# Expert tiles multiplied on VectorE first, odd ones finished there and even ones on GpSimd, with the first row maxima woven into the chunk stage

## The chip, the cores and the metric

The kernel runs on one core of a Trainium2 chip. Its time is the device time in microseconds (us) of one execution; several executions are timed, and their median is given.

## What is computed

One layer of a small language model, for 2 sequences of 2048 tokens with 64 channels, in float32: a hashed embedding; a causal linear attention of 8 heads; and a layer with softmax attention (4 query heads, 2 key heads of 16 channels) and 8 experts. The last part matters here:

```python
h = h + _L0_attn_ref(_layernorm(h), Q, E)                 # chunk stage
...                                                       # softmax attention: x = x + y @ wo.T
weights = ...                                             # softmax over 8 experts, top 2, renormalised
for e in range(NE):
    hh = silu(flat @ w1[e].T) * (flat @ w3[e].T)
    out = out + weights[:, e:e + 1] * (hh @ w2[e].T)
return x + out
```

## The kernel before

The program has one instruction stream for each engine, written by hand, with semaphores between them; each stream is executed in its order. The 4096 tokens are 8 blocks of 512 (4 tiles of 128). There are three stages.

**Chunk stage** (0 to about 165 us). A loop over the 8 blocks gathers the embedding rows, computes the linear attention of the block (`queries`, `omega`, `first_states`, `second_states`, `from_chunk`, `output`, `turn_output`) and, one block later, normalises its result and makes the rotated queries and keys of the softmax attention (`turn_h`, `qk_products`, `v_products` on TensorE; `post_add`, `post_mean`, `post_center`, `post_input`, `post_rotate`, `rest_of_high`, `rest_of_middle` on VectorE). The queries and keys are split into three bfloat16 parts, written to DRAM and read back in 12 copies (`spread_parts` on SyncE). The last block's turn comes in the attention stage, as the `last_...` events of its first ten steps.

**Attention stage** (about 165 to 451 us). 80 steps, one for each block of 512 queries and 128 keys, with four `score` products, four exponentials on ScalarE and four `weigh` products. Ahead of a block, 280 *units* find the maximum of each row: `max_units` on TensorE makes scores in a PSUM bank, and `maxima` on VectorE reduces them (one reduction a unit). Block 0 has 11 units, block 1 has 27. When a block's units are done, VectorE splits the maxima into three parts (`m3_ok`), `row` turns them on TensorE, and ScalarE copies them and issues three DMAs into `Qs`; a block's first score waits for these (`m_in`). Eight units of block 1 (`EARLY`) come ahead of step 0; `plan_units` deals out the others over the steps, and all of block 1's must be in step 0.

**Expert stage** (about 451 us to the end). 88 tiles q, 11 of 128 hidden rows for each block of tokens. For a tile TensorE makes two products of 64x512 in two PSUM banks (`gates`), ScalarE takes the silu of the first into `sg` (2 buffers), GpSimd multiplies it by the experts' shares into `sgs` (2 buffers), VectorE multiplies that by the second product into `hh` (4 buffers), and TensorE multiplies by w2 and adds up in the lower half of bank 6 for even tiles of a block and in the upper half for odd ones (`down`). Three pairs of banks are in use (`GATES`): `gates(q)` waits until VectorE has finished tile q-3. TensorE issues the gates of two tiles and then the `down` products of the two tiles before. Beside the tiles there are events on each engine, listed by tile in `TILE_EVENTS`: the end of the attention for blocks 6 and 7 (`norm`, `y_turn`, `y_product`, `y_sum`, `x_norm`), the router (`x_turn`, `x_product`, `top_...`), the shares (`spread`, `turn`) and the output of a block (`finish`).

`dve.drain()` makes VectorE wait for its own writes. A tile is called even or odd by its number q. The functions that the change touches:

Of the kernel before, what the change touches and what calls it, by code (L numbers as in the profile page):

```python
# [13 lines left out]
P = 128  # L14
C = 64
# [45 lines left out]
def program(nc, ids, table, hash_w, lq, le, le2, ln1, ln2, wqk, wrot, wv, wo, wr, w1, w3, w2, cos, sin, out):  # L61
    with ExitStack() as ctx:
# [96 lines left out]
        sg, sgs, hh = pexp[:, 0, 0:2, :], pexp[:, 0, 2:4, :], pexp[:, 1, :, :]  # L159
        SLOTS = NH  # L160
# [3 lines left out]
        masks_ok = sem("masks_ok")  # L164
# [32 lines left out]
        gu_ps, sg_ok, sgs_ok, hh_ok, w2_done = sem("gu_ps"), sem("sg_ok"), sem("sgs_ok"), sem("hh_ok"), sem("w2_done")  # L197
# [19 lines left out]
        EARLY = 8  # L217
# [54 lines left out]
        def plan_banks():  # L272
# [33 lines left out]
        LAST_BLOCK_EVENTS = [("last_input", {"dve": 0}), ("last_turn", {"pe": 1, "act": 2}),  # L306
                             ("last_qk", {"pe": 3, "dve": 4}), ("last_rotated", {"pe": 4, "dve": 5}), ("last_high", {"act": 6, "dve": 7}),
                             ("last_v", {"pe": 5, "act": 6}), ("last_middle", {"act": 8, "dve": 9})]
# [68 lines left out]
        beside("norm", 7, pe=1, dve=0)  # L377
        for i, turn_at, product_at in ((6, 3, 4), (7, 6, 8)):
            beside("y_turn", i, pe=turn_at, act=turn_at)
            beside("y_product", i, pe=product_at)  # L380
            beside("y_sum", i, dve=product_at - 1)
            beside("root", i, pool=product_at)
            beside("x_norm", i, dve=product_at + 2)
# [10 lines left out]
        for n in range(1, NBLK):  # L394
            beside("finish", n - 1, pe=n * NKT + FINISH_AT, dve=n * NKT + FINISH_AT - 1)
# [49 lines left out]
        def _(pool):  # L445
# [67 lines left out]
            does = {"x_norm": x_norm, "root": root}  # L513

            for found in EVENTS["pool"]:
# [13 lines left out]
        def _(act):  # L529
# [97 lines left out]
            post_roots(NBLK - 1)  # L627

            def row(j):
# [3 lines left out]
                wait(act, m_in, at(j, 0, 48))  # L633
# [76 lines left out]
        def _(dve):  # L710
# [160 lines left out]
            def post_rotate(n):  # L871
# [6 lines left out]
                rotated_sum(n)  # L878

            def last_rotate(i):  # L880
# [3 lines left out]
                dve.wait_ge(cs_in, at(n, 32, 32))  # L884
                rotate_part(n, i, 6)
                if i:
                    dve.drain()
                    rotated_sum(n)
# [11 lines left out]

            prep_embed(0)
            prep_norm(0)
            for n in range(NBLK):
                states(n)
                if n > 1:
                    rest_of_high(n - 2)
                if n:
                    post_add(n - 1)
                    post_mean(n - 1)
                    post_center(n - 1)  # L910
                omega_mask(n, 0)
                if n > 1:
                    rest_of_middle(n - 2)
                if n:
                    post_input(n - 1)
                omega_mask(n, 1)
                if n + 1 < NBLK:
                    prep_embed(n + 1)
                    prep_norm(n + 1)
                if n:  # L920
# [624 lines left out]
```

## Time and profile before

| | us |
|---|---|
| median of 3 runs | 624.43 (624.06 to 626.44) |
| the profiled execution | 624.18 |
| its span, from the first to the last instruction | 622.4 |
| outside of the span | 1.78 |
| TensorE busy | 538.9 (87% of the span) |
| VectorE busy | 414.1 |
| ScalarE busy | 305.6 |
| GpSimd busy | 228.9 |

The profile is of one execution. PE is TensorE's matrix products, PEld its weight loads, DVE is VectorE, ACT ScalarE, POOL GpSimd, SPq and ACTq the DMA queues of SyncE and ScalarE. "PE busy" is modelled, so a PE that waits between two products may still count as busy; where it waits is better seen in the starts of its weight loads. The granted clock is a share of 2.4 GHz.

### The profile page before, as it was taken

What the parts mean: (1) busy time and instruction counts of PE and PEld (TensorE: products, weight loads), DVE (VectorE), ACT (ScalarE), POOL (GpSimd) and SP (SyncE); (2) the same over time, 40 slices, a digit from 0 to 9 for tenths busy, and PEclk for the clock granted to TensorE, in tenths of its full rate; (3) what the DMA queues carried; (4) which work ended last, traced back from release to release, by engine and by line L of the source; (5) the groups of instructions that cost most, each with busy time, mean ns of one, the idle gap of its engine ahead of it and who ended that gap; (6) DMA issues with size and microseconds to landing.
All of it is one profiled execution on the core that took longest, in us unless ns stands there. A gap on an engine that the chain in (4) does not pass through costs nothing.

```text
span 622.4 us, 10708 instructions
## 1 busy us (share of the span) xinstructions
PE 538.9 (87%) x3640; PEld 224.1 (36%) x3640; DVE 414.1 (67%) x802; ACT 305.6 (49%) x630; POOL 228.9 (37%) x236
## 2 busy tenths in 40 slices
PE   0289998998767979898999999999899989999996
PEld 0145555555322323243334333344333322332331
DVE  6457888888587879887886766865146458444443
ACT  2045555555312435555765776867643343434432
POOL 6776777740000000101010010010166655687774
PEclk9999999999956989899999999999999999999999
DMA  3410333333210001000000000000000000000000
GB/s 74 95 19 13 96 92 88 97 88 84 83 41 1 2 1 52 8 1 2 1 2 1 2 1 2 2 2 1 2 0 2 9 1 9 9 9 9 6 4 17
DMA packets 18791, 15.98 MB, mean 26 GB/s; under 512 B 10161, under 2 KB 15025, under 8 KB 18737
## 3 DMA queue, kind: packets, MB, share of 16 engines
q1 hardware_dynamic: 14896, 13.05, 7.6%
q0 software_dynamic: 3072, 2.14, 2.4%
q8 instruction: 30, 0.49, 0.3%
q10 hardware_dynamic: 768, 0.10, 0.1%
q14 instruction: 25, 0.20, 0.1%
HBM read 11.77 MB, written 3.41 MB: 24 GB/s over the span
## 4 chain that ended last, share of the span: by engine, by line
issue 56%; PE 20%; POOL 18%; DVE 3%; POOLq 2%; ACT 1%; DVEq 0%; ACTq 0%
PE ps L1447 11%; POOL emb L467 10%; PE ps L1460 7%; POOL embw L462 5%; POOL pexp L524 1%; DVE pexp L1108 1%; POOLq L505 1%; POOL rr L509 1%; PE ps L1467 1%; POOL h_all L511 1%; PE ps L1372 0%; ACT pexp L703 0%; PE ps L1382 0%; DVE tk L1039 0%; ACT hT L697 0%
## 5 line engine op out<-in xcount | busy, mean ns | idle before, releaser
L685 ACT ACTIVATE pexp<-ps 128x512 f32<-128x512 f32 (+3 forms) x320 | 155.8, 537 | 110.2 <-PE ps L1309 53.8
L934 DVE TENSOR_REDUCE mxc<-ps 128x1 f32<-128x512 f32 (+3 forms) x280 | 173.9, 670 | 53.3 <-PE ps L1278 34.5
L1278 PE MATMUL ps<-Ks,Qs 96*128 96x512 bf16 (+3 forms) x320 | 108.9, 368 | 16.2 <-DVE mxc L934 13.4
L1309 PE MATMUL ps<-Qs,Ks 99*128 99x512 bf16 (+3 forms) x320 | 108.5, 356 | 5.1 <-ACT pexp L685 3.7
L1108 DVE TENSOR_TENSOR pexp<-pexp,ps 128x512 f32<-128x512 f32 x88 | 60.5, 687 | 77.3 <-POOL pexp L524 54.3
L499 POOL TENSOR_SCALAR var<-var 128x4 f32<-128x4 f32 x8 | 1.5, 193 | 292.3 <-DVE var L979 292.3
L703 ACT ACTIVATE pexp<-ps 128x512 f32<-128x512 f32 x88 | 52.3, 597 | 89.6 <-PE ps L1447 86.3
L1447 PE MATMUL ps<-products,w 64*128 64x512 f32 x352 | 93.8, 631 | 2.0 <-DVE pexp L1108 2.0
L1324 PE MATMUL ps<-pexp,Vn 128*32 128x512 f32 (+3 forms) x640 | 77.6, 558 | 1.2 <-ACT hT L643 0.7
L467 POOL DMA_INDIRECT emb<-table,rows x64 | 63.4, 990 | 19.5 <-issue 19.5
L524 POOL TENSOR_TENSOR pexp<-pexp,rp 128x512 f32<-128x512 f32 x44 | 55.6, 1274 | 36.1 <-ACT pexp L703 27.1
L1460 PE MATMUL ps<-pexp,w2S 128*64 128x512 f32 x176 | 59.2, 616 | 4.4 <-DVE pexp L1108 3.3
L524 POOL TENSOR_TENSOR pexp<-pexp,share 128x512 f32<-128x512 f32 x44 | 55.0, 1271 | 17.0 <-ACT pexp L703 15.4
L1278 PEld LDWEIGHTS ps<-Ks,Qs 96*128 96x128 bf16 x320 | 31.8, 101 | 75.4 <-issue 60.0
L1309 PEld LDWEIGHTS ps<-Qs,Ks 99*128 99x128 bf16 x320 | 31.6, 99 | 55.7 <-ACT pexp L685 37.5
L1447 PEld LDWEIGHTS ps<-products,w 64*128 64x128 f32 x352 | 27.8, 185 | 51.8 <-issue 32.0
L462 POOL DMA_INDIRECT embw<-hash_w,rows x32 | 31.7, 991 | 13.9 <-issue 12.9
L1120 PE MATMUL ps<-ident,rr 128*128 128x128 f32 x32 | 5.7, 304 | 29.2 <-DVE rr L790 29.2
L1460 PEld LDWEIGHTS ps<-pexp,w2S 128*64 128x64 f32 x176 | 12.5, 135 | 46.1 <-issue 23.5
L1312 PE MATMUL ps<-neg_s_gt_t,identb 128*128 128x128 bf16 x128 | 27.2, 224 | 0.0
L1280 PE MATMUL ps<-neg_t_lt_s,identb 128*128 128x128 bf16 x128 | 26.4, 231 | 0.0
L837 DVE TENSOR_TENSOR pexp<-ps,keep 128x1024 f32<-128x1024 f32 x16 | 19.6, 1225 | 6.7 <-PE ps L1160 5.7
(182 smaller groups left out, 609.6 us busy)
## 6 DMA issues: line engine op xcount, KB each, us to landing
Qs<-qk_parts SPq DMA_DIRECT2D x48, 64.0 KB
qk_parts<-qkp SPq DMA_DIRECT2D x8, 288.0 KB, 2.5
csb<-cos SPq DMA_DIRECT2D x8, 192.0 KB, 2.8
csb<-sin SPq DMA_DIRECT2D x8, 192.0 KB, 2.9
Ks<-qk_parts SPq DMA_DIRECT2D x48, 32.0 KB
emb<-table,rows POOLq DMA_INDIRECT x64
out<-fin SPq DMA_DIRECT2D x8, 128.0 KB, 1.9
w<-w SPq DMA_DIRECT2D x2, 352.0 KB, 5.4
```

The costliest lines, as they stand in the source:

```text
L462: pool.indirect_dma_start(embw[:, n % RING, t, :], None, hash_w, bass.IndirectOffsetOnAxis(ap=rows[:, n * TPB + t, 2:3], axis=0)).then_inc ...
L467: pool.indirect_dma_start(emb[:, n % RING, t, h, :], None, table, bass.IndirectOffsetOnAxis(ap=rows[:, n * TPB + t, h:h + 1], axis=0)).the ...
L524: tt(sgs[:, q % 2, :], sg[:, q % 2, :], share_tiles[n], ALU.mult).then_inc(sgs_ok, 1)
L685: a.activation(pexp[:, g % 2, h, off:], score_bank(g, h)[:, off:], ACT.Exp, scale=float(HD) ** -0.5).then_inc(exp_ok, 1)
L703: a.activation(sg[:, q % 2, :], bank[2 * (q % GATES)], ACT.Silu).then_inc(sg_ok, 1)
L934: v.tensor_reduce(mxc[:, h:h + together, t, c], unit_bank(u)[:, 0:together * w].rearrange("p (h s) -> p h s", s=w), AX, ALU.max).then_inc( ...
L1108: v.tensor_tensor(hh[:, q % SLOTS, :], sgs[:, q % 2, :], bank[2 * (q % GATES) + 1], ALU.mult).then_inc(hh_ok, 1)
L1278: last_mm = mm(dst, Qs[0:KSC, BLOCKS[j], h + i, t * P:(t + 1) * P], Ks[0:KSC, j // BPS * BPS + c, (h + i) // 2, 0:w], start=True, stop=(c ...
L1309: last = mm(dst[:, off:], Ks[:, i // BPS * BPS + s // TPB, h // 2, s % TPB * P:(s % TPB + 1) * P], Qs[:, BLOCKS[i], h, off:], start=True, ...
L1324: last = mm(bank[7][h * VW:(h + 1) * VW, off:], Vn[:, i // BPS * (T // P) + s, h // 2 * VW:(h // 2 + 1) * VW], pexp[:, g % 2, h, off:], st ...
L1447: last = mm(bank[2 * (q % GATES) + k], w13[half, j * P:(j + 1) * P], xT[half, q // NKT, :], start=True, stop=True)
L1460: mm(bank[6][j % 2 * C:(j % 2 + 1) * C, :], w2S[:, j, :], hh[:, q % SLOTS, :], start=(j < 2), stop=(j >= NKT - 2)).then_inc(w2_done, 1)
```

## The change

It has these parts:

- **Experts.** VectorE multiplies silu by the second product at once, into `hu` (3 buffers, in the memory of the embedding ring), and this frees the PSUM banks (`gates` waits on `hu_ok`). The product with the shares comes after it: GpSimd makes it for even tiles, VectorE for odd ones, into one of 6 buffers. `down` products go in pairs of one block, later than before, and the eleventh tile's is split into two of 256 columns, one in each half of the bank.
- **First maxima.** Of block 0's 11 units, 8 move ahead of the end of the chunk stage (`FROM_CHUNKS`): two after `qk_products(6)`, two after `v_products(6)`, two after the last `from_chunk`, two after the last `output`. `EARLY` becomes 12.
- **Work moved from VectorE to GpSimd:** the sum, the first rest and the second rest of block 6's and block 7's queries and keys, and the normalisation of block 7 (`last_input`, with a power in place of ScalarE's root and VectorE's reciprocal).
- **`row`** issues one DMA in place of three.
- Some events beside the tiles are one tile later on VectorE.

```diff
-        sg, sgs, hh = pexp[:, 0, 0:2, :], pexp[:, 0, 2:4, :], pexp[:, 1, :, :]
-        SLOTS = NH
+        sg = pexp[:, 0, 0:2, :]
+        hu = emb[:, :, :, :, :].rearrange("p r t s c -> p r (t s c)")
+        hh_tiles = [pexp[:, 1, s, :] for s in range(NH)] + [pexp[:, 0, s, :] for s in (2, 3)]
+        HU, SLOTS = RING, len(hh_tiles)
...
-        EARLY = 8
+        EARLY = 12
+        FROM_CHUNKS = (2, 4, 6, 8)
...
-                give(u, (6, 7, 4, 5)[u % 4] if u < U_END[0] else (3, 4, 5)[u % 3])
+                give(u, u % 2 if u < FROM_CHUNKS[2] else u % 4 if u < U_END[0] else (3, 4, 5)[u % 3])
...
+            def last_input(n):
+                block = slice(n * TPB, (n + 1) * TPB)
+                pool.wait_ge(squared, at(n))
...
+                tt(hn[:, :, :].rearrange("p t (s c) -> p t s c", s=2), xc[:, :, :].unsqueeze(2).to_broadcast([P, TPB, 2, C]),
+                   st[:, 6, :].unsqueeze(2).unsqueeze(3).to_broadcast([P, TPB, 2, C]), ALU.mult).then_inc(hn_ok, 1)
+                tt(x_all[:, block, :], xc[:, :, :], bcast(st[:, 5, :], C), ALU.mult).then_inc(last_x_ok, 1)
...
+            last_sum(NBLK - 2)
+            last_high(NBLK - 2)
+            last_middle(NBLK - 2)
...
-                pool.wait_ge(sg_ok, at(q))
-                pool.wait_ge(shares_ok, at(n))
-                wait(pool, hh_ok, at(q - 2))
-                tt(sgs[:, q % 2, :], sg[:, q % 2, :], share_tiles[n], ALU.mult).then_inc(sgs_ok, 1)
+                if q % 2 == 0:
+                    pool.wait_ge(hu_ok, at(q))
+                    pool.wait_ge(shares_ok, at(n))
+                    wait(pool, w2_done, at(q - SLOTS))
+                    tt(hh_tiles[q % SLOTS], hu[:, q % HU, :], share_tiles[n], ALU.mult).then_inc(hh_ok[0], 1)
...
-                for g in range(3):
-                    act.dma_start(Qs[KSC + g:KSC + g + 1, BLOCKS[j], :, :].rearrange("p h (i t) -> p (h i) t", t=P),
-                                  mrow[g * NH * TPB:(g + 1) * NH * TPB, :]).then_inc(m_in, 16)
+                act.dma_start(Qs[KSC:KROWS, BLOCKS[j], :, :].rearrange("g h (i t) -> g (h i) t", t=P),
+                              mrow[:, :]).then_inc(m_in, 16)
...
-                wait(act, sgs_ok, at(q - 2))
+                wait(act, hu_ok, at(q - 2))
                 a.activation(sg[:, q % 2, :], bank[2 * (q % GATES)], ACT.Silu).then_inc(sg_ok, 1)
-                if j == 2 and n:
+                if n and j == 3 - n % 2:
                     finish_copy(n - 1)
...
+                else:
+                    maxima(0, FROM_CHUNKS[0])
                 if n:
                     post_rotate(n - 1)
-            rest_of_high(NBLK - 2)
+            maxima(FROM_CHUNKS[0], FROM_CHUNKS[2])
             post_add(NBLK - 1)
             post_mean(NBLK - 1)
-            post_center(NBLK - 1)
...
-            maxima(0, 3)
-            rest_of_middle(NBLK - 2)
-            maxima(3, U_END[0])
+            maxima(FROM_CHUNKS[2], FROM_CHUNKS[3])
+            maxima(FROM_CHUNKS[3], U_END[0])
             maxima(U_END[0], U_END[0] + EARLY)
...
-                dve.wait_ge(sgs_ok, at(q))
-                wait(dve, w2_done, at(q - SLOTS))
-                v.tensor_tensor(hh[:, q % SLOTS, :], sgs[:, q % 2, :], bank[2 * (q % GATES) + 1], ALU.mult).then_inc(hh_ok, 1)
+                dve.wait_ge(sg_ok, at(q))
+                if q % 2 and q >= HU:
+                    dve.wait_ge(hh_ok[0], at((q - HU) // 2))
+                v.tensor_tensor(hu[:, q % HU, :], sg[:, q % 2, :], bank[2 * (q % GATES) + 1], ALU.mult).then_inc(hu_ok, 1)
+                if q % 2:
+                    dve.drain()
+                    dve.wait_ge(shares_ok, at(q // NKT))
+                    wait(dve, w2_done, at(q - SLOTS))
+                    v.tensor_tensor(hh_tiles[q % SLOTS], hu[:, q % HU, :], share_tiles[q // NKT], ALU.mult).then_inc(hh_ok[1], 1)
+                    dve.drain()
...
+                if n == NBLK - 1:
+                    pe.wait_ge(consts_ok, at(0))
+                    pe.wait_ge(om_ok, at(n, 2, 2))
+                    max_units(0, FROM_CHUNKS[0])
                 first_states(n, 1)
...
+            max_units(FROM_CHUNKS[1], FROM_CHUNKS[2])
             output(NBLK - 1)
+            max_units(FROM_CHUNKS[2], FROM_CHUNKS[3])
             turn_output(NBLK - 1)
...
-                wait(pe, hh_ok, at(q - GATES))
+                wait(pe, hu_ok, at(q - GATES))
...
+                if j < NKT - 1:
+                    last = mm(half, w2S[:, j, :], hh_tiles[q % SLOTS], start=(j < 2), stop=False)
+                else:
+                    for k in range(2):
+                        part = slice(k * BLK // 2, (k + 1) * BLK // 2)
+                        last = mm(bank[6][HALF[k], part], w2S[:, j, :], hh_tiles[q % SLOTS][:, part], start=False, stop=True)
...
+            DOWNS = [[n * NKT + j for j in range(k, min(k + 2, NKT))] for n in range(NBLK) for k in range(0, NKT, 2)]
...
+                while DOWNS[done][-1] < first - 1:
+                    for q in DOWNS[done]:
+                        down(q)
+                    done += 1
```

## Rows read from the trace of the kernel before

**Rows 1.** Waits in the expert stage: in all, times, longest (us).

```profile
DVE pexp L1108 <- POOL pexp L524: 54.3, 51, 6.9
...
PEld ps L1460 <- DVE pexp L1108: 22.5, 24, 2.4
```

**Rows 2.** Stretches: length, busy PE, PEld, DVE, ACT, POOL, granted clock, DMA.

```profile
175.00:180.00 5.00, 4.46 (x16) 1.43 (x15) 4.39 (x8) 1.55 (x2) 0.00 (x0) 0.50 0.29 75
...
350.00:400.00 50.00, 47.25 (x321) 17.47 (x317) 35.62 (x73) 35.40 (x73) 2.93 (x4) 1.00 0.01 1
...
451.40:476.00 24.60, 23.32 (x97) 7.54 (x90) 12.59 (x21) 10.18 (x17) 16.73 (x16) 1.00 0.00 1
...
500.30:523.50 23.20, 19.35 (x68) 5.21 (x66) 16.31 (x32) 9.22 (x14) 12.69 (x11) 1.00 0.03 7
...
539.50:613.70 74.20, 73.70 (x291) 22.56 (x289) 34.73 (x54) 28.93 (x49) 56.80 (x47) 1.00 0.03 8
```

**Rows 3.** Timeline from chunks to attention: start, duration, engine, line, operation, idle before.

```profile
162.22 1.95 PE L1201 MATMUL ps<-products,leS 128*64 128x256 f32 x16 [1.16 <-ACT products L576]
...
164.65 0.44 PE L1208 MATMUL ps<-ident,oT 128*128 128x128 f32 x2 [0.48 <-ACT oT L571]
...
174.50 0.18 DVE L952 TENSOR_TENSOR m<-mneg,m 128x16 bf16<-128x16 f32 x1
...
175.37 1.90 ACTq L637 DMA_DIRECT2D Qs<-mrow  x3
...
180.84 0.61 PE L1309 MATMUL ps<-Qs,Ks 99*128 99x512 bf16 x1 [1.32 <-DMA Qs<-mrow]
...
182.02 5.29 DVE L934 TENSOR_REDUCE mxc<-ps 128x1 f32<-128x512 f32 x9 [1.44 <-PE ps L1278]
...
188.60 5.81 DVE L934 TENSOR_REDUCE mxc<-ps 128x1 f32<-128x384 f32 x10
...
195.34 0.17 DVE L952 TENSOR_TENSOR m<-mneg,m 128x16 bf16<-128x16 f32 x1
```

**Rows 4.** Timeline of the expert stage, same columns: weight loads, a silu, GpSimd products.

```profile
454.18 3.72 POOL L524 TENSOR_TENSOR pexp<-pexp,rp 128x512 f32<-128x512 f32 x3 [6.39 <-ACT pexp L703]
...
572.72 0.30 PEld L1447 LDWEIGHTS ps<-products,w 64*128 64x128 f32 x4 [0.81 <-issue]
...
573.89 0.60 ACT L703 ACTIVATE pexp<-ps 128x512 f32<-128x512 f32 x1 [1.47 <-PE ps L1447]
574.57 2.50 POOL L524 TENSOR_TENSOR pexp<-pexp,share 128x512 f32<-128x512 f32 x2 [0.80 <-DVE pexp L1108]
574.63 0.20 PEld L1460 LDWEIGHTS ps<-pexp,w2S 128*64 128x64 f32 x4 [0.76 <-DVE pexp L1108]
575.64 0.30 PEld L1447 LDWEIGHTS ps<-products,w 64*128 64x128 f32 x4 [0.81 <-issue]
...
603.09 0.20 PEld L1460 LDWEIGHTS ps<-pexp,w2S 128*64 128x64 f32 x4 [0.76 <-issue]
...
604.95 0.30 PEld L1447 LDWEIGHTS ps<-products,w 64*128 64x128 f32 x4 [0.81 <-DVE pexp L1108]
...
607.65 0.20 PEld L1460 LDWEIGHTS ps<-pexp,w2S 128*64 128x64 f32 x4 [0.76 <-issue]
```

**Rows 5.** Single lines (ns least/median/most), then timelines: VectorE beside GpSimd.

```profile
L1108 DVE TENSOR_TENSOR pexp<-pexp,ps x88: 674/687/690, 455.5 to 616.0; 128x512 f32<-128x512 f32 x88
...
L868 DVE TENSOR_TENSOR rp<-rp x8: 687/688/690, 61.7 to 217.6; 96x512 f32<-96x512 f32 x8
...
443.54 0.42 DVE L977 TENSOR_TENSOR sq<-x_all 128x256 f32<-128x256 f32 x1
...
461.02 1.27 POOL L524 TENSOR_TENSOR pexp<-pexp,rp 128x512 f32<-128x512 f32 x1 [1.61 <-ACT pexp L703]
...
461.49 1.07 DVE L977 TENSOR_TENSOR sq<-x_all 128x256 f32<-128x256 f32 x1
```

**Rows 6.** Timeline of the end of the expert stage: its last copy.

```profile
617.87 0.60 ACT L697 ACTIVATE hT<-ps 128x512 f32<-128x512 f32 x1 [3.48 <-PE ps L1460]
```

More of the change, by code:

```diff
@@ L375, in beside @@
                 TILE_EVENTS[engine][g].append((name, i))
-        beside("norm", 7, pe=1, dve=0)
+        beside("norm", 7, pe=1, dve=1)
         for i, turn_at, product_at in ((6, 3, 4), (7, 6, 8)):
@@ L394, in program @@
         for n in range(1, NBLK):
-            beside("finish", n - 1, pe=n * NKT + FINISH_AT, dve=n * NKT + FINISH_AT - 1)
+            beside("finish", n - 1, pe=n * NKT + FINISH_AT, dve=n * NKT + FINISH_AT)
         @block.sync
@@ L899, in rest_of_middle @@
                 dve.drain()
[L901 to L920, printed above, removed]
-                    post_rotate(n - 1)
-            rest_of_high(NBLK - 2)
-            post_add(NBLK - 1)
-            post_mean(NBLK - 1)
-            post_center(NBLK - 1)
             def maxima(first, last):
@@ L953, in maxima @@
                     dve.drain()
-            maxima(0, 3)
-            rest_of_middle(NBLK - 2)
-            maxima(3, U_END[0])
+            prep_embed(0)
+            prep_norm(0)
+            for n in range(NBLK):
+                states(n)
+                if n > 1:
+                    rest_of_high(n - 2)
+                if n:
+                    post_add(n - 1)
+                    post_mean(n - 1)
+                    post_center(n - 1)
+                omega_mask(n, 0)
+                if n > 1:
+                    rest_of_middle(n - 2)
+                if n:
+                    post_input(n - 1)
+                omega_mask(n, 1)
+                if n + 1 < NBLK:
+                    prep_embed(n + 1)
+                    prep_norm(n + 1)
+                else:
+                    maxima(0, FROM_CHUNKS[0])
+                if n:
+                    post_rotate(n - 1)
+            maxima(FROM_CHUNKS[0], FROM_CHUNKS[2])
+            post_add(NBLK - 1)
+            post_mean(NBLK - 1)
+            maxima(FROM_CHUNKS[2], FROM_CHUNKS[3])
+            maxima(FROM_CHUNKS[3], U_END[0])
             maxima(U_END[0], U_END[0] + EARLY)
@@ L1225, in v_products, with bank_read, max_units @@
                 last.then_inc(v_ps, 1)
+            def bank_read(user):
+                if user:
+                    kind, k = user
+                    pe.wait_ge(mx_ok if kind == "unit" else exp_ok, at(k))
+            def max_units(first, last):
+                for u in range(first, last):
+                    j, t, h, together, c = UNITS[u]
+                    k = REACH[j]
+                    w = BLK if c < k else (t + 1) * P
+                    pe.wait_ge(qk_in, at(BLOCKS[j], 12 * 16, 12 * 16))
+                    bank_read(UNIT_WAIT[u])
+                    for i in range(together):
+                        dst = unit_bank(u)[:, i * w:(i + 1) * w]
+                        last_mm = mm(dst, Qs[0:KSC, BLOCKS[j], h + i, t * P:(t + 1) * P], Ks[0:KSC, j // BPS * BPS + c, (h + i) // 2, 0:w], start=True, stop=(c < k))
+                        if c == k:
+                            last_mm = mm(dst[:, t * P:(t + 1) * P], identb[:, :], neg_t_lt_s[:, :], start=False, stop=True)
+                    last_mm.then_inc(mx_ps, 1)
             pe.wait_ge(masks_ok, at(0))
@@ L1256, in _ @@
                     chunk_sums(n + 1)
+            max_units(FROM_CHUNKS[1], FROM_CHUNKS[2])
             output(NBLK - 1)
+            max_units(FROM_CHUNKS[2], FROM_CHUNKS[3])
             turn_output(NBLK - 1)
[L1259 to L1281 removed]
+            max_units(FROM_CHUNKS[3], U_END[0])
             reader = {}
@@ L1459, in down @@
                         pe.wait_ge(eT_ok, at(n - 1))
-                mm(bank[6][j % 2 * C:(j % 2 + 1) * C, :], w2S[:, j, :], hh[:, q % SLOTS, :],
-                   start=(j < 2), stop=(j >= NKT - 2)).then_inc(w2_done, 1)
+                half = bank[6][j % 2 * C:(j % 2 + 1) * C, :]
+                if j < NKT - 1:
[4 more added lines that the diff above has]
+                        last = mm(bank[6][HALF[k], part], w2S[:, j, :], hh_tiles[q % SLOTS][:, part], start=False, stop=True)
+                last.then_inc(w2_done, 1)
             def finish(n):
@@ L1476, in _ @@
                 gates(first + 1)
-                ready = first - (first > 0 and (first - 1) % NKT == 0)
-                for q in range(downs, ready):
+                while DOWNS[done][-1] < first - 1:
+                    for q in DOWNS[done]:
+                        down(q)
+                    done += 1
+                events(TILE_EVENTS["pe"][first + 1])
+            for together in DOWNS[done:]:
+                for q in together:
                     down(q)
-                downs = ready
-                events(TILE_EVENTS["pe"][first + 1])
-            for q in range(downs, NBLK * NKT):
-                down(q)
             finish(NBLK - 1)
```

82 lines of the change are left out of this document (41 added, 41 removed).

## The prediction

> **What bounds the kernel now.** I read the page first, then the waits of the expert stage, then its timeline, then the same for the turn from chunks to attention. The three stages have different limits.
>
> In the expert stage the reader is to see a chain through four engines. VectorE waits 54.3 us for GpSimd, and the weight loads of TensorE's `down` wait 22.5 us for VectorE [rows 1]. How much of that is lost shows in an undisturbed round of two tiles: gates at 572.72, `down` pair at 574.63, next gates at 575.64, so 1.91 + 1.01 = 2.92 us [rows 4]. In 23 rounds from 539.5 to 613.7 TensorE passes for busy 73.70 of 74.20 us [rows 2]. Its own need is 23 x 1.91 = 43.9 for gates; 19 pairs and 2 single `down` at 1.01 and 2 triples at 1.86 (603.09 to 604.95) make 24.9; 4 `finish` add 0.79 each (604.95 to 607.65 is 2.70 in place of 1.91) [rows 4]. Sum 72.0, so only 2.2 us of that stretch are waits. More waits lie in the first half.
>
> In the attention stage TensorE is busy 47.25 of 50 us between 350 and 400 [rows 2], so what is won before it stays won. Its start is bound otherwise: VectorE reduces units without a pause (5.29 us for 9, 5.81 for 10, so 0.585 each), the first score comes at 180.84 after a wait for the DMA, and block 1's maxima are ready only at 195.34 + 0.17 = 195.51 [rows 3].
>
> **First maxima and `EARLY`.** Before: `turn_output` at 164.65, eleven units, block 0's maxima ready at 174.68, three DMA issues from 175.37 on, first score at 180.84 [rows 3]. After, six units stand in TensorE's stream ahead of the last `output` and two behind it. The price for `turn_output` lies between nothing and VectorE's pace, 6 x 0.585 = 3.5 us; I take 2, as `output` waits 1.16 us today [rows 3] and the units fall partly into such gaps. VectorE then adds and sums block 7 (two operations like the 0.42 us one of 256 columns [rows 5], 1.0 with gaps) and has 5 units left, 3.0 us: 166.7 + 0.4 + 1.0 + 3.0 = 171.1. The split into three parts takes 195.51 - 194.41 = 1.1 [rows 3], so 172.2, which is 2.5 earlier.
>
> The single DMA then goes out at about 172.9 (0.7 behind, as 174.68 to 175.37). At the old 5.47 us from first issue to first score it would land by 178.4. But 12 units now stand ahead of that score. TensorE has three banks for them, so it gets to the last one when VectorE has read nine: 173.0 + 9 x 0.6 = 178.4, and the score starts near 179.2, only 1.6 us earlier, but with 4 units less behind it. VectorE has 27 units of block 1 from 173.0: 27 x 0.585 = 15.8. Between 187.31 and 188.60 it stood in block 7's normalisation [rows 3], 1.3 us that GpSimd now does while it is idle (0.00 busy from 175 to 180 [rows 2]); its five or so operations at up to 1.27 us each end near 177, and the product that needs them is in step 1, near 190. So 173.0 + 15.8 + 1.1 = 189.9; I allow 1 us for the first score between the units: 191.0, a gain of 4.5. Its bounds: 5.6 without that 1 us, and 2.9 (1.6 + 1.3) if TensorE, at a granted clock of 0.50 from 175 to 180 [rows 2], can't feed the units faster than today.
>
> **The rest of the moved work.** Block 6's and 7's sum and two rests leave VectorE: 0.69 us each [rows 5], replaced by GpSimd products of 1.27. Block 6's lie beside the first units, block 7's in steps 5 to 9; behind them wait ScalarE's two copies of parts, and behind these SyncE's queue with the copies through DRAM, which blocks 7 and 6 need only as fifth and sixth in the order. Cost nothing; without this cover it would be 3 x 0.6 us. `row` issues one DMA in place of three, 1.3 us less of ScalarE's 1.90 [rows 3], ahead of exponentials. Together I take 0.5, bounds 0 and 2.
>
> Turn and attention: 4.5 + 0.5 = **5.0 us** faster, bounds 2.9 and 7.6.
>
> **Experts, an undisturbed round.** Count from the start of an even tile's gates. Its silu starts at 1.17 and takes 0.60, GpSimd today starts 0.08 after that [rows 4]; I use 0.08 for each handover. So silu 1.17 to 1.77, `hu` on VectorE (0.69 [rows 5]) 1.85 to 2.54, GpSimd's product 2.62 to 3.89. The odd tile, 0.96 later: silu 2.13 to 2.73, `hu` 2.81 to 3.50, its product on VectorE from 3.58. That one reads two operands in SBUF, and here a row speaks against the change: such an operation of 256 columns takes 0.42 us alone, but 1.07 beside GpSimd's 1.27, ending at 462.56 where GpSimd ended at 462.29 [rows 5]. It was held until GpSimd ended, and 0.27 of its 0.42 came after. So the odd product starts in effect at 3.89 and ends 0.69 - 0.15 later, at 4.43: 0.85 us in place of 0.69. `hu` isn't held: its form, SBUF and PSUM, has a most of 0.690 in 88 [rows 5], with GpSimd busy 56.80 of 74.20 us [rows 2]. The next `hu` can start at 2.92 + 1.85 = 4.77, so VectorE has 0.34 us to spare in a round and TensorE sets the pace. Gates of tile q need `hu` of q-3: spare 3.88 - 2.54 = 1.34, which absorbs a `finish`. The `down` pairs come a round later and wait for nothing.
>
> The Trainium skill, SBUF — State Buffer, section "SBUF: two separate sides", says that VectorE and GpSimd share one port pair under an exclusive lock: a VectorE operation with two SBUF inputs fully blocks until the GpSimd instruction ends. By that rule the odd product would end a full 0.69 after GpSimd, at 4.58, still ahead of 4.77; where VectorE sets the pace (11 odd tiles) it would cost 11 x 0.15 = 1.7 us more than by the row, 612.6 in all.
>
> 539.5 to the end of the gates: gates 43.9, 21 pairs 21.2, 4 split tiles, 4 `finish` 3.2. Two 256-column products in opposite halves have a row: 16 records in 1.95 [rows 3], so 0.49 for the split tile's four, in place of 1.01. Sum 43.9 + 21.2 + 2.0 + 3.2 = 70.3 against 74.2; I take 3.7, bounds 1.5 (the split alone, 3 x 0.5) and 3.9.
>
> **500.3 to 523.5** (the top-two router on VectorE): VectorE is busy 16.31 us in 32 instructions [rows 2]. Five odd products add 4.3, 37 gaps of 0.08 make 3.0: 23.6 against 23.2 today. I take no gain; bounds 2 worse (each odd product waiting a whole 1.27) and 4.3 better (they hide in waits).
>
> **451.4 to 476.0**: six pairs of gates 11.5, four pairs of `down` 4.0, six events at 0.79 4.7: 20.2 of 24.6, so at most 4.4. VectorE: 12.59 [rows 2] + 6 x 0.85 + 27 x 0.08 = 19.9, from about 2.8 on, when the first silu is there (GpSimd's start at 454.18 [rows 4]): 22.7, a gain of 1.9. Tile 12's gates need `hu` of tile 9 alone, so it is nearer the first: 3.5.
>
> The two stretches between have no waits: 0.5 for split tiles. **The end**: the last gates end at about 613.7, the last copy starts at 617.87 [rows 6], 4.2 later. After, counted from the end of the last gates (2.0 in the round above), GpSimd's last product ends at 1.9 and VectorE's at 2.4; the pair of `down` it frees runs to 3.0, the split tile to 3.5, the copy starts at 3.6: 0.6.
>
> Experts: 3.5 + 0 + 0.5 + 3.7 + 0.6 = **8.3 us**, bounds 1.9 - 2 + 0.3 + 1.5 + 0 = 1.7 and 4.4 + 4.3 + 1 + 3.9 + 0.6 = 14.2.
>
> **Sum.** 624.18 for the profiled execution (622.4 span and 1.78 around it) - 5.0 - 8.3 = 610.9. The median, 624.43, is 0.25 above it; I forecast **611.0**, its own range by likely errors 607 to 614.5.
>
> **Rivals.**
> - *VectorE's odd products hide altogether*: the router stretch gains its 4.3, the first one 4.4, the turn 6: 624.2 - 6 - 13.7 = 604.5. For it: 54.3 us of waits that fall away; against it: 16.31 busy of 23.2. 0.17.
> - *The woven units win nothing*: TensorE runs them at the half clock, `turn_output` is late by the whole 3.5 and the first score stays at 180.84; only the 1.3 remains: 624.2 - 1.3 - 8.3 = 614.6. For it: clock 0.50. 0.13.
> - *VectorE becomes the bound of all rounds*: handovers of 0.17 and an odd product that waits for GpSimd in full: 0.69 + 0.17 + 1.27 + 0.17 + 0.69 + 0.17 = 3.16 a round; the last stretch is 23 x 3.16 + 4 x 0.95 = 76.5, 2.3 worse, the router 2.5 worse, the first still 1.9 better and 1.1 from the rest: 624.2 - 5 + 1.8 = 621.0. 0.09.
> - *Slower*: GpSimd's product also holds `hu` of the odd tile. Then a round is 0.69 + 0.08 + 1.27 + 0.08 + 0.69 + 0.08 + 0.69 = 3.58; the last stretch 86.1, 11.9 worse, the router some 3 worse: 624.2 - 5 + 15 = 634. It decides from about 3.35 a round. Against it: the most of 0.690. 0.03.
> - *No change*: the stalls only move to the `down` products, whose hidden operand comes through GpSimd as before; about 624. 0.03. For it: TensorE passes for busy in 73.70 of 74.20.
>
> **How the numbers follow.** The forecast's own case has 0.55. 604 to 617 takes in it, the first two rivals and most of the bounds; it leaves out the last three. Within 0.5% (3.1 us, about what a measurement of this kernel can tell from no change) lie half of the third rival and the last one. Faster 0.90, same 0.06, slower 0.04.
>
> **What would show it.** First score near 179, block 1's maxima near 191; rounds of 2.92 in the last stretch with no weight load waiting for VectorE; the odd product near 0.85 us with `hu` at 0.69; 500 to 523 as long as before, VectorE busy nearly throughout; last copy 3.6 behind the gates. I am wrong if VectorE's odd product takes over 1.1 us or `hu` grows, or if the first score comes later than 180.

## The result

The changed kernel takes 603.29 us in the median of four executions (599.3 to 605.58), the kernel before 624.24 (622.89 to 626.44): ratio 0.9654, interval 0.9586 to 0.9723. The forecast of 611.0 had the sign and the larger part of the gain; the time lies below the range of 604 to 617. In a second group of runs the changed kernel gave 601.14 (599.34 to 604.56), ratio 0.9631 (0.9589 to 0.9673).

The profiled execution took 601.06 (span 599.0). Against the span of 622.4 before, the gain stands in two places: 13.1 us by the first expert gates (451.46 before, 438.39 after) and 10.4 us behind them. I had forecast 5.0 and 8.3.

From chunks to attention, the timeline of the changed kernel (start, duration, engine, line, operation, idle before), beside [rows 3]:

```profile
148.29 0.44 PE L1248 MATMUL ps<-ident,oT 128*128 128x128 f32 x2
...
165.34 0.44 PE L1248 MATMUL ps<-ident,oT 128*128 128x128 f32 x2
...
170.72 0.18 DVE L959 TENSOR_TENSOR m<-mneg,m 128x16 bf16<-128x16 f32 x1
...
171.65 1.33 ACTq L672 DMA_DIRECT2D Qs<-mrow  x1
...
178.12 0.63 PE L1356 MATMUL ps<-Qs,Ks 99*128 99x512 bf16 x1
...
189.37 0.17 DVE L959 TENSOR_TENSOR m<-mneg,m 128x16 bf16<-128x16 f32 x1
```

`turn_output` is late by 0.7 us, block 0's maxima are ready 3.8 earlier (174.50 before), the first score 2.7 (180.84), block 1's maxima 6.0 (195.34). The first line is block 6's `turn_output`, ahead of all woven units (the first is at 156.65); before, it came at 148.89. So 0.6 us of each number stood there already. Counted from it, the last `turn_output` is 1.3 us late and block 1's maxima are 5.4 earlier.

An undisturbed round of the experts, same view; before, gates at 572.72 and 575.64 [rows 4]:

```profile
573.01 0.30 PEld L1492 LDWEIGHTS ps<-products,w 64*128 64x128 f32 x4 [0.81 <-issue]
...
573.17 1.29 POOL L561 TENSOR_TENSOR pexp<-emb,share 128x512 f32<-128x512 f32 x1 [1.48 <-PE ps L1507]
...
573.85 1.16 DVE L1147 TENSOR_TENSOR pexp<-emb,share 128x512 f32<-128x512 f32 x1 [0.16 <-issue]
...
574.93 0.20 PEld L1507 LDWEIGHTS ps<-pexp,w2S 128*64 128x64 f32 x4 [0.76 <-POOL pexp L561]
...
575.93 0.30 PEld L1492 LDWEIGHTS ps<-products,w 64*128 64x128 f32 x4 [0.81 <-DVE emb L1142]
```

The round is still 2.92 us, as TensorE's own work makes it. What changed is that nearly all rounds are like this one, which the stretches show (length, busy PE, PEld, DVE, ACT, POOL, granted clock, DMA); beside [rows 2]:

```profile
438.40:459.90 21.50, 19.73 (x88) 6.76 (x84) 16.57 (x24) 9.60 (x16) 8.36 (x9) 1.00 0.00 0
...
483.80:506.00 22.20, 17.39 (x66) 4.83 (x64) 16.84 (x36) 9.12 (x14) 6.10 (x5) 0.92 0.03 6
...
521.70:590.30 68.60, 68.60 (x298) 22.26 (x296) 55.95 (x76) 28.91 (x49) 29.37 (x23) 1.00 0.04 8
```

The last row is the work of tiles 42 to 87, cut off 0.55 us ahead of the end of the last gates (590.85), so the same work takes 69.1 us in place of 74.2. TensorE passes for busy all through it. GpSimd is busy 29 us there in place of 57, VectorE 56 in place of 35.

The costliest of the changed instructions (groups of the stretch from 440 to 594 us: count, busy us and mean ns, idle time before):

```profile
L1142 DVE TENSOR_TENSOR emb<-pexp,ps 128x512 f32<-128x512 f32 x88 | 59.2, 686 | 25.1 <-ACT pexp L738 19.9 <-issue 3.6 <-PE ps L1492 1.2
...
L1147 DVE TENSOR_TENSOR pexp<-emb,share 128x512 f32<-128x512 f32 x22 | 21.9, 995 | 3.5 <-issue 3.2 <-PE ps L1511 0.3
L1147 DVE TENSOR_TENSOR pexp<-emb,rp 128x512 f32<-128x512 f32 x22 | 19.5, 885 | 3.3 <-issue 2.9 <-PE ps L1507 0.2
```

`hu` (L1142) kept its 0.69 us with GpSimd beside it; the odd product (L1147) took 0.94 in the mean of 44, from 0.69 to 1.23, and 1.16 in the round shown.

### The profile page after: what moved, and what is told of

The parts are those of the page before. It is cut to its first block, busy times and chain, and to the rows that moved or that the text cites. A ratio compares the mean times of both kernels' runs of the same rounds, so it can differ in the third digit from the quotient of the medians.

```text
span 599.0 us, 10807 instructions
## 1 busy us (share of the span) xinstructions
PE 525.4 (88%) x3656; PEld 223.9 (37%) x3656; DVE 445.3 (74%) x836; ACT 305.5 (51%) x628; POOL 186.3 (31%) x205
## 4 chain that ended last, share of the span: by engine, by line
PE 63%; DVE 13%; POOL 9%; issue 8%; ACT 3%; DVEq 2%; DMA 1%; POOLq 0%; SPq 0%; ACTq 0%
PE ps L1492 11%; PE ps L1371 10%; PE ps L1356 9%; PE ps L1284 9%; PE ps L1507 5%; POOL emb L470 5%; DVE mxc L941 5%; POOL embw L465 3%; PE ps L1183 2%; PE ps L1241 2%; PE ps L1232 1%; DVE pexp L872 1%; PE ps L1419 1%; PE ps L1286 1%; PE ps L1359 1%
## 5 line engine op out<-in xcount | busy, mean ns | idle before, releaser
L1142 DVE TENSOR_TENSOR emb<-pexp,ps 128x512 f32<-128x512 f32 x88 | 59.2, 686 | 25.1 <-ACT pexp L738 19.9
L1371 PE MATMUL ps<-pexp,Vn 128*32 128x512 f32 (+3 forms) x640 | 76.4, 550 | 1.3 <-ACT hT L678 0.7
L561 POOL TENSOR_TENSOR pexp<-emb,rp 128x512 f32<-128x512 f32 x22 | 28.7, 1304 | 57.8 <-DVE emb L1142 54.6
L1507 PE MATMUL ps<-pexp,w2S 128*64 128x512 f32 x160 | 44.8, 627 | 1.6 <-ACT hT L732 1.4
L561 POOL TENSOR_TENSOR pexp<-emb,share 128x512 f32<-128x512 f32 x22 | 28.3, 1288 | 38.8 <-DVE emb L1142 32.6
L613 ACT ACTIVATE products<-ps 128x1024 f32<-128x1024 f32 x16 | 16.4, 1024 | 16.2 <-PE ps L1232 16.2
L1147 DVE TENSOR_TENSOR pexp<-emb,share 128x512 f32<-128x512 f32 x22 | 21.9, 995 | 3.5 <-issue 3.2
```

Of the source, the lines that this page charges most:

```text
L561: tt(hh_tiles[q % SLOTS], hu[:, q % HU, :], share_tiles[n], ALU.mult).then_inc(hh_ok[0], 1)
L1142: v.tensor_tensor(hu[:, q % HU, :], sg[:, q % 2, :], bank[2 * (q % GATES) + 1], ALU.mult).then_inc(hu_ok, 1)
L1371: last = mm(bank[7][h * VW:(h + 1) * VW, off:], Vn[:, i // BPS * (T // P) + s, h // 2 * VW:(h // 2 + 1) * VW], pexp[:, g % 2, h, off:], st ...
L1507: last = mm(half, w2S[:, j, :], hh_tiles[q % SLOTS], start=(j < 2), stop=False)
```

## The experiments

Executions of one kernel differ by 0.6 to 8 us. For the changed kernel the longer ones had the lower mean granted clock (599.3 us at 0.982, 605.58 at 0.968), so a term of 2 us often can't be read from medians. For these I use the traces: the start of a marked instruction, and the length of the expert stage, from the table load on ScalarE 1.29 us ahead of the first silu to the start of the last copy of the experts' outputs (165.66 us before, 155.23 after). Stretches of the expert stage go from the first weight load of one tile's gates to that of another's.

### One DMA for a row, alone

Added to the kernel before, with the counts of `m_in` to match:

```diff
-                for g in range(3):
-                    act.dma_start(Qs[KSC + g:KSC + g + 1, BLOCKS[j], :, :].rearrange("p h (i t) -> p (h i) t", t=P), mrow[g * NH * TPB:(g + 1) * NH * TPB, :]).then_inc(m_in, 16)
+                act.dma_start(Qs[KSC:KROWS, BLOCKS[j], :, :].rearrange("g h (i t) -> g (h i) t", t=P), mrow[:, :]).then_inc(m_in, 16)
```

> The kernel before, with one thing of the change: `row` issues one DMA in place of three. Theory A (ScalarE's queue): at each of the eight rows ScalarE issues three DMAs for about 1.8 us ahead of the exponentials that TensorE waits for, one takes about 0.75, and the traces of before and after differ by about 1.05 us a row from block 1 on; seven rows then give 7 us, 617.3 in all (616 to 618.5), and the idle time of ScalarE ahead of the exponential behind a row falls from 1.94 to about 0.9 us. Rival B (what was predicted: the issues are hidden but for 0.5 us): 623.7.

Measured: 618.21 us against 623.69 of the runs of before beside it, ratio 0.9894 (0.9832 to 0.9955). Theory A. The cost could be read from the trace of before; here row 4 on ScalarE, then on TensorE:

```profile
337.97 1.81 ACTq L637 DMA_DIRECT2D Qs<-mrow  x3
339.88 1.87 ACT L685 ACTIVATE pexp<-ps 128x256 f32<-128x256 f32 x7 [1.94 <-PE ps L1324]
...
340.31 0.28 PE L1309 MATMUL ps<-Qs,Ks 99*128 99x256 bf16 x1 [1.33 <-ACT pexp L685]
```

The same places with the one DMA:

```profile
334.83 0.76 ACTq L636 DMA_DIRECT2D Qs<-mrow  x1
335.69 1.43 ACT L684 ACTIVATE pexp<-ps 128x256 f32<-128x256 f32 x5 [0.89 <-PE ps L1311]
...
336.13 0.28 PE L1308 MATMUL ps<-Qs,Ks 99*128 99x256 bf16 x1 [0.28 <-ACT pexp L684]
```

ScalarE executes its stream in order, so the next exponential stands behind the issues, and TensorE's next score behind that exponential. TensorE stood still for 1.33 us, and now for 0.28. From row to row the traces differ by 1.09 us at row 1, 1.03 at row 3, 1.05 and 1.04 at rows 4 and 5; by nothing at rows 2 and 6, where ScalarE had time to spare. By the table load ahead of the first silu it is 5.9 us (452.21 against 446.30).

### The changed kernel with three DMAs again

```diff
+                for g in range(3):
+                    act.dma_start(Qs[KSC + g:KSC + g + 1, BLOCKS[j], :, :].rearrange("p h (i t) -> p (h i) t", t=P), mrow[g * NH * TPB:(g + 1) * NH * TPB, :]).then_inc(m_in, 16)
-                act.dma_start(Qs[KSC:KROWS, BLOCKS[j], :, :].rearrange("g h (i t) -> g (h i) t", t=P), mrow[:, :]).then_inc(m_in, 16)
```

> The changed kernel, `row` issuing three DMAs again. Theory A (ScalarE's queue): 7 us slower than the changed kernel, 610.3 (608.5 to 611.5), with 1.8 us of issues at each row and the milestones later by one more microsecond a block. Rival B (the issues are hidden): 603.8.

Measured: 606.27 us (604.15 to 608.41), between the two theories and outside theory A's range. The traces say why. From block 3's maxima to block 6's it took 129.89 us in place of 126.74, three rows at 1.05 again. But block 2's had come 1.66 us earlier than in the trace of the changed kernel, and the clock differs there. This kernel, then the changed one, by stretches:

```profile
180.00:190.00 10.00, 6.41 (x33) 2.39 (x33) 8.81 (x21) 2.15 (x4) 0.00 (x0) 1.00 0.00 0
190.00:200.00 10.00, 9.70 (x70) 3.96 (x67) 7.30 (x12) 4.34 (x14) 0.00 (x0) 0.83 0.02 5
```

```profile
180.00:190.00 10.00, 7.43 (x29) 3.12 (x29) 8.92 (x20) 1.79 (x3) 0.00 (x0) 0.67 0.00 0
190.00:200.00 10.00, 10.00 (x60) 4.20 (x58) 6.04 (x10) 3.73 (x10) 0.00 (x0) 0.68 0.02 5
```

The column behind GpSimd's is the granted clock: this execution was at 2.4 GHz from 180 on but for a third of the second ten us, the other spent two thirds of the whole twenty at 1.2. A third trace decides it: the kernel without the split of the eleventh tile (below) has the turn and the attention of the changed kernel, and its clock in these stretches was that of the three DMAs:

```profile
180.00:190.00 10.00, 6.41 (x34) 2.39 (x34) 8.81 (x20) 2.20 (x4) 0.00 (x0) 1.00 0.00 0
190.00:200.00 10.00, 9.70 (x69) 3.97 (x67) 7.30 (x12) 4.31 (x14) 0.00 (x0) 0.83 0.02 5
...
224.30 0.18 DVE L959 TENSOR_TENSOR m<-mneg,m 128x16 bf16<-128x16 f32 x1
```

It has block 2's maxima at 224.30, the three DMAs at 224.35, the changed kernel at 226.01. So the clock is worth the 1.7 us, and rows 0 to 2 cost nothing in the changed kernel. At the first gates the three DMAs are 4.1 us behind (440.82 against 436.70): that is their price in the changed kernel, where theory A had 7.

### The moved work back on VectorE

The last block's normalisation (`last_input`), and the sums and rests of blocks 6 and 7, return to VectorE:

```diff
-        LAST_BLOCK_EVENTS = [("last_input", {"pool": 0}), ("last_turn", {"pe": 1, "act": 2}),
+        LAST_BLOCK_EVENTS = [("last_input", {"dve": 0}), ("last_turn", {"pe": 1, "act": 2}),
...
-            last_sum(NBLK - 2)
-            last_high(NBLK - 2)
-            last_middle(NBLK - 2)
...
             maxima(FROM_CHUNKS[0], FROM_CHUNKS[2])
+            rest_of_high(NBLK - 2)
             post_add(NBLK - 1)
             post_mean(NBLK - 1)
+            post_center(NBLK - 1)
```

> The changed kernel, with the last block's normalisation, the sums and the two rests of the last two blocks on VectorE again, and nothing else. Theory C (VectorE is the limit until block 2's maxima are ready, so all of its work counts): block 1's maxima 1.3 us later than 189.37, and block 2's another 2 us later (three operations of 0.69 us): 606.6 in all (605.5 to 607.5). Rival D (as predicted, all but the 1.3 us of normalisation is hidden): 604.6.

Measured: 606.50 us (606.02 to 606.98), theory C by the total, but its parts are larger than the 1.3 and 2 expected. VectorE's timeline in this kernel:

```profile
184.77 0.69 DVE L793 TENSOR_TENSOR hn<-xc,st 128x512 f32<-128x512 f32 x1
185.38 0.42 DVE L863 TENSOR_TENSOR x_all<-xc,st 128x256 f32<-128x256 f32 x1
...
191.82 0.17 DVE L928 TENSOR_TENSOR m<-mneg,m 128x16 bf16<-128x16 f32 x1
...
213.85 0.69 DVE L871 TENSOR_TENSOR rp<-rp 96x512 f32<-96x512 f32 x1
...
226.21 0.68 DVE L896 TENSOR_TENSOR rp<-rp,qkp 96x512 f32<-96x512 f32 x1
...
231.26 0.18 DVE L928 TENSOR_TENSOR m<-mneg,m 128x16 bf16<-128x16 f32 x1
```

Block 1's maxima are late by 2.4 us (191.82 against 189.37), 1.4 of it there already at block 0's maxima and 1.0 more by the normalisation. From there to block 2's it takes 39.44 us in place of 36.64, though only a sum and a rest, 1.4 us, lie between. The waits for TensorE behind the sum grow: VectorE stands 1.93 us before the unit at 221.45, and 0.57 at the same place in the changed kernel. But TensorE was at the half clock from 217.7 to 221.1 here and not in the changed kernel, so the 2.8 us are not block 7's work alone. Two other kernels with block 7's work on VectorE, the one before with one DMA and the one with the experts' part alone, spent as long at the half clock between these maxima as the changed kernel did (6.8 us), and took 38.78 and 38.33 us. That puts the work, which I had called hidden, at about 2 (an estimate from these traces); the rest stays open.

### No units among the chunks

```diff
-        FROM_CHUNKS = (2, 4, 6, 8)
+        FROM_CHUNKS = (0, 0, 0, 0)
```

> The changed kernel, with all eleven units of block 0 behind the last `turn_output` again (twelve of block 1 stay ahead of the first score). If the woven units are what brings the maxima forward: VectorE has eight units of 0.585 us more behind the chunks, block 0's maxima come about 3.5 us later than 170.72 and block 1's about 4 later than 189.37: 607.3 in all (606 to 608.5). Rival (woven units win nothing, the moved work and the single DMA did it): 603.5.

Measured: 603.48 us (601.99 to 605.90), as if the units brought nothing. The trace says otherwise:

```profile
148.93 0.44 PE L1248 MATMUL ps<-ident,oT 128*128 128x128 f32 x2
...
164.69 0.44 PE L1248 MATMUL ps<-ident,oT 128*128 128x128 f32 x2 [0.48 <-ACT oT L608]
...
173.69 0.18 DVE L959 TENSOR_TENSOR m<-mneg,m 128x16 bf16<-128x16 f32 x1
...
181.04 0.63 PE L1356 MATMUL ps<-Qs,Ks 99*128 99x512 bf16 x1
```

`turn_output` is 0.65 us earlier, the maxima 3.0 later, the first score 2.9, block 1's maxima 2.8 (192.16). So both kernels ran once more, on one chip.

> The changed kernel itself once more, beside the other kernels of this group, so that they can be set against it on one chip: 601 to 605.

> The changed kernel with the eleven units of block 0 behind the last `turn_output`, once more beside the changed kernel: the medians of 603.48 and 603.29 said nothing of the weaving, while the traces put block 1's maxima 2.8 us later without it. Theory J (the trace is right, executions with different clocks hid it): 2.5 us slower than the changed kernel of this group. Rival K (what the weaving brings is given back at the half clock): within 0.5 us of it.

Measured: 601.14 us (599.34 to 604.56) and 603.29 (602.23 to 608.03). That is 2.15 in the medians, with ranges that overlap; the intervals of the ratios to the kernel before (0.9589 to 0.9673, 0.9623 to 0.9700) overlap too. The traces give the size. From the last `turn_output` to block 1's maxima the four agree: 24.0 and 23.9 us with the units woven in, 27.5 and 27.5 without. But the units delay that `turn_output`, and by more than the 0.65 us above, as the first execution without them was 0.64 later already at block 6's (148.93 against 148.29). From block 6's to the last one it took 15.76 us in both traces without the units and 17.05 and 17.06 with them. So the units cost 1.3 and win 3.5: 2.2 us, near theory J's 2.5 and the medians.

### The expert stage alone

The kernel before with the experts' part of the change (`hu`, `hh_tiles`, the two products, `DOWNS`, the split `down`), its turn and its attention untouched.

> The kernel before, with the change to the expert stage alone (order of the two products, odd ones on VectorE, the split eleventh tile, `finish` a tile later for VectorE). Theory A (the two halves of the change add up; the traces put 10.3 us to the experts): 613.7 (612.5 to 615). Rival B (as predicted for the experts, 8.3): 615.7. Rival C (part of what the experts won only followed from the earlier start): 618 or more.

Measured: 613.99 us, ratio 0.9834 (0.9786 to 0.9881). That is 8.7 us below the kernel before beside it, so the medians reject rival C but can't choose between theory A and rival B. Its expert stage takes 156.71 us, against 165.66 before and 155.23 after. The 1.5 us that it lacks stand in the first twelve tiles (23.02 us, changed kernel 21.52), where TensorE was at the half clock from 458.2 to 461.6; all later stretches are those of the changed kernel. But for that, the two halves of the change add up.

### All products on GpSimd, all on VectorE

```diff
-                if q % 2 == 0:
+                if ON_POOL[q]:
                     pool.wait_ge(hu_ok, at(q))
```

with `ON_POOL` true for every tile in the first kernel, for none in the second, and VectorE's part its complement.

> The changed kernel, with every product with the shares on GpSimd and none on VectorE. Theory D (TensorE sets the pace of undisturbed rounds, VectorE that of the router stretch): GpSimd needs 2 x 1.30 of the 2.92 us of a round, the last stretch stays as it is, and the router stretch loses five products of about 0.9 us from VectorE: 600 (599 to 602). Rival E (GpSimd's two products back to back are late for the `down` pair a round behind: the odd one ends at 5.3 after the start of the round, the second `down` begins at 5.34): weight loads wait for GpSimd, 0.2 to 0.5 us a round, 610 to 615.

Measured: 599.67 us (599.13 to 605.09), ratio 0.9609 (0.9564 to 0.9654), so not slower than the changed kernel. Expert stage 153.67 us. The total is theory D's, the place is not: the first twelve tiles gave 1.6 us (21.52 to 19.93), the router stretch 0.36 in place of the four expected, and the end lost 0.4. So it isn't the odd products on VectorE that brought the experts' gain; a kernel without them has it in full. What is left of the change there, the early release of the banks, the later `down` and the split, was tried apart for the split alone. Weight loads of `down` do wait for GpSimd, 20 times (us in all, times, longest):

```profile
PEld ps L1509 <- POOL pexp L563: 15.7, 20, 1.5
```

But the idle weight loads overlap products still running, and 2 x 1.29 us fit into the round: tiles 42 to 87 take 69.13 us, as with the odd ones on VectorE.

> The changed kernel, with every product with the shares on VectorE and none on GpSimd. Theory F (VectorE's four operations of 0.69 us and 0.08 between them set the pace): rounds of 3.08 in place of 2.92, 0.95 more at each `finish`, the router stretch 3.9 longer: 612 (608 to 616), and the product takes about 0.69 us in place of 0.94 since GpSimd is idle beside it. Rival G (what VectorE loses by GpSimd's neighbourhood is as much as the even products cost it): 604.

Measured: 623.12 us (622.01 to 623.62), ratio 0.9993 (0.9971 to 1.0014): all of the experts' gain is lost, and that of the turn with it. Theory F, but 11 us short. Three lines of its expert timeline show VectorE's pace:

```profile
585.13 0.69 DVE L1144 TENSOR_TENSOR emb<-pexp,ps 128x512 f32<-128x512 f32 x1 [0.16 <-issue]
...
585.98 0.69 DVE L1149 TENSOR_TENSOR pexp<-emb,share 128x512 f32<-128x512 f32 x1 [0.16 <-issue]
...
588.66 0.30 PEld L1494 LDWEIGHTS ps<-products,w 64*128 64x128 f32 x4 [2.00 <-DVE emb L1144]
```

Products with a `drain` between them lie 0.16 us apart, not 0.08, so that a round is 4 x 0.85 = 3.4 us, and each `finish` adds its two operations to that. The product takes 0.69 us beside an idle GpSimd.

### The eleventh tile not split

```diff
-                if j < NKT - 1:
-                    last = mm(half, w2S[:, j, :], hh_tiles[q % SLOTS], start=(j < 2), stop=False)
-                else:
...
+                last = mm(half, w2S[:, j, :], hh_tiles[q % SLOTS], start=(j < 2), stop=(j >= NKT - 2))
```

> The changed kernel, with the eleventh tile's `down` as one product over 512 columns in half of the array's rows, as before, in place of two products of 256 columns in opposite halves. Theory H (the split saves 0.5 us each wherever TensorE sets the pace, six of eight places): 3 us slower, 606.3. Rival I (the split is hidden behind other waits): 603.3.

Measured: 602.08 us (602.01 to 607.14). By the medians rival I; but the mean granted clock of these executions was 0.983 in three of four, and the changed kernel at 0.982 took 599.3. The expert stage is longer by 2.67 us (157.90 against 155.23), as theory H has it. Where a split tile stands (weight loads of the changed kernel; then without the split):

```profile
529.49 0.20 PEld L1511 LDWEIGHTS ps<-pexp,w2S 128*64 128x64 f32 x4 [0.76 <-DVE pexp L1147]
...
530.07 0.30 PEld L1492 LDWEIGHTS ps<-products,w 64*128 64x128 f32 x4 [0.39 <-issue]
```

```profile
528.65 0.19 PEld L1506 LDWEIGHTS ps<-pexp,w2S 128*64 128x64 f32 x2 [0.76 <-DVE pexp L1147]
529.65 0.30 PEld L1492 LDWEIGHTS ps<-products,w 64*128 64x128 f32 x4 [0.81 <-DVE emb L1142]
```

0.58 us in place of 1.00. By stretches the split saves 0.42 us at each of six places, and nothing to 0.1 at the first and the last.

### Rows from SyncE, and a better split of the products

```diff
+        SP_ROWS = (1, *range(3, NBLK))
...
+            def send_row(j):
+                sp.wait_ge(mrow_ok, at(j))
+                sp.dma_start(Qs[KSC:KROWS, BLOCKS[j], :, :].rearrange("g h (i t) -> g (h i) t", t=P), mrow[:, :]).then_inc(m_in, 16)
...
+                if n == NBLK - 1:
+                    send_row(1)
                 spread_parts(n)
+            for j in range(3, NBLK):
+                send_row(j)
...
+                if j not in SP_ROWS:
```

> The changed kernel, with the DMA of rows 1 and 3 to 7 issued on SyncE, which is idle then, and not on ScalarE. Theory A (ScalarE's queue is what the rows cost): ScalarE is held no more behind the copy, but TensorE waits only 0.28 us at a row by now, so six rows give 1 to 2 us: 601.5 against 603.3. Rival L (one DMA in place of three helped since it lands earlier): no gain, or a loss of some 0.1 us a row by the longer way over a second engine, 603.3 to 604.

Measured: 600.48 us (598.61 to 606.89) against 601.14 of the changed kernel beside it: not to be told apart. ScalarE and SyncE at row 4:

```profile
326.35 0.26 ACT L680 ACTIVATE mrow<-ps 48x128 bf16<-48x128 bf16 x1
...
326.51 0.90 ACT L731 ACTIVATE pexp<-ps 128x256 f32<-128x256 f32 x3
...
326.63 0.70 SPq L439 DMA_DIRECT2D Qs<-mrow  x1
```

The exponential now follows the copy at once, and by the first gates 1.8 us are won (436.71 against 438.50 in the second trace of the changed kernel). Of these 1.0 come at rows 3 to 5, in steps of 0.30 to 0.37, as theory A says; 0.8 were there by block 2's maxima, where this trace spent less time at the half clock (3.4 us from 185 to 200, the other 6.8). By the gates of tile 12 only 0.3 is left, for the first twelve tiles took 23.02 us in place of 21.55:

```profile
437.20:458.84 21.64, 19.91 (x82) 6.99 (x80) 16.26 (x25) 9.23 (x16) 8.51 (x9) 0.92 0.00 0
```

TensorE was granted 0.92 here, where the changed kernel had 1.00 in its first twelve tiles; whether the earlier start brought the lower clock wasn't tried. The Trainium skill (Trainium Kernel Development and Optimization, section "Key Constraints") says that issuing DMAs from several engines concurrently only saves the sequencer's issue time; the trace agrees, with 1.0 us at rows 3 to 5, for in this kernel that time stood ahead of an exponential.

The last kernel adds, on top of that:

```diff
+        ON_POOL = [q % 2 == 0 or q < 12 or 24 <= q < 34 for q in range(NBLK * NKT)]
```

> The changed kernel, with the rows on SyncE as in the run beside it, and GpSimd with all products of tiles 0 to 11 and 24 to 33, where VectorE set the pace; odd tiles stay on VectorE elsewhere. From the traces of the changed kernel and of that with all products on GpSimd: 2.1 us less in tiles 0 to 11, 0.35 less in 24 to 33, so 2.4 us faster than the run beside it, about 599. Rival: 0.5 or less, since tiles 12 to 23 give back what the first stretch wins (they took 0.5 us more with all on GpSimd).

Measured: 597.90 us (596.96 to 600.53), ratio 0.9581 (0.9543 to 0.9619), 2.6 less than beside it, with ranges that overlap, and the lowest median of all. The expert stage takes 153.27 us (156.72 beside it), the first twelve tiles 19.93 (23.02). But 1.5 of both differences goes with the half clock in the run beside it. Against the second trace of the changed kernel the stage is 2.0 shorter, 1.6 in the first twelve tiles and 0.4 in 24 to 33. Tiles 12 to 23 gave nothing back: 23.92 us in all three.

## Why the prediction was wrong

**The step that failed** is the term for "the rest of the moved work": "`row` issues one DMA in place of three ... Together I take 0.5, bounds 0 and 2", with the sums and rests at "Cost nothing". I weighed the 1.3 us against ScalarE's load once, at the first row, and not at each of eight rows against the exponential behind it. It measured 5.9 us on the kernel before and 4.1 on the changed one, 1.05 at each of the rows 3 to 5. The row that says so, the 1.33 us that TensorE waits for ScalarE at 340.31, stood in the trace I had. The rests and sums have a price too: steps 5 to 9 were named as their cover, but VectorE's units are what blocks 1 and 2 wait for, and block 7's part came to 2.8 us in the traces, about 2 at equal clock. From block 1's maxima to the first gates the kernel before took 256.1 us and the changed one 249.0 (with 2.7 us less at the half clock): 7.1 where I had 0.5.

**The turn.** I forecast 4.5 at block 1's maxima; it was 6.0, with the 0.6 by which this execution was ahead at block 6's `turn_output`. The last `turn_output` lost 0.7 (1.3 from block 6's) and not 2, so block 0's maxima came at 170.72 (172.2 forecast), the first score at 178.12 (179.2) and block 1's maxima at 189.37 (about 191). By the experiments weaving is 2.2 of it, block 6's work on GpSimd, which I had at nothing, 1.4, and block 7's normalisation 1.0. The half clock between 170 and 180 that the second rival feared was there (0.50 from 175 to 180, after TensorE had been busy 5.98 of the 10 us before 170), and TensorE fed the units nevertheless: VectorE was busy 4.98 of the 5 us.

**The experts** came out step by step near the forecast: first stretch 3.0 (3.5), the router stretch 0.95 (0), the two between 0.8 (0.5), the last stretch 5.1 (3.7), the end 0.6 (0.6, the last copy 3.60 us behind the gates as forecast). The 1.4 too little in the last stretch is two mistakes in TensorE's sum. The 0.79 of a `finish` comes from a place between the gates of two tiles, and holds there again (548.65 to 551.35 is 2.70); behind a `down` pair it adds 0.58 (533.00 to 533.58), and two of the four stand so. And the last of the 21 pairs of `down` lies behind the stretch. The bounds had 3.9 as the most.

**The odd product** was forecast at 0.85 us. Beside a GpSimd product it was held as argued: in the round shown it began at 573.85, GpSimd ended at 574.46, and it ended at 575.01, 0.55 later, as in all 32 beside such a product (0.54 forecast). Its length was not as forecast. It took 0.69 in the 12 other cases, about 0.91 where VectorE was on time, and 1.15 to 1.23 in 15 cases where VectorE ran late and came to it earlier within GpSimd's product. So the mean of 0.94 is near 0.85 by luck, and the sign that I had named, over 1.1 us, came true in a third of the cases without costing TensorE its pace. `hu` was never held. The Trainium skill (SBUF — State Buffer, section "SBUF: two separate sides") has the later of the two block fully until the other ends; the trace differs, for alone the product takes 0.69, and 0.14 of that was done under GpSimd's. What I missed besides is the 0.16 between two VectorE operations with a `drain` between them, where I used 0.08.

**The rivals.** 604.5, where odd products hide altogether, is nearest in time but not in mechanism: its four us in the router stretch were one. "VectorE becomes the bound of all rounds" was false for half of the products, and is what happens with all of them (623.12).

## What to carry to other kernels

An engine that issues DMAs is held for them: count the issues at every place where they stand, find the instruction queued behind them and who waits for it, and multiply by the places. Work on an engine that paces a stage has no cover, however many steps it is spread over; ask of "hidden" what the engine's own next deadline is. A price read at one place in an engine's order, as the 0.79 of `finish`, need not hold at another. And set two traces side by side only where their clocks agree: a common point ahead of the change shows what stood there already.

## What the runs showed of the hardware beyond that

The DMAs of a row took ScalarE 0.61 us each where there were three, and 0.755 for the one that carries three times as much (medians over all rows; at the first row the one took 1.33).

The start of a kernel varies with the clock. In the second trace without the woven units TensorE was granted 0.74 between 40 and 60 us, and `turn_output` came at 168.87; in the first trace of the same kernel the clock was at its full level there, as in the second trace of the changed kernel, and it came at 164.69. The two second traces:

```profile
40.00:60.00 20.00, 18.13 (x156) 10.41 (x158) 10.27 (x25) 8.69 (x21) 12.79 (x25) 0.74 0.09 15
```

```profile
40.00:60.00 20.00, 17.28 (x194) 9.86 (x198) 13.22 (x32) 9.86 (x22) 12.79 (x25) 1.00 0.09 15
```

All that follows is shifted by it: block 6's `turn_output` came 4.18 us later and the last one too. The trace with all products on GpSimd has such a spell as well (half clock from 42.8 to 49.6), and its block 6's `turn_output` came at 151.94 in place of about 148.3. So the length of a stage was the better measure for 3 us.
